# Copying a gather table in even pieces, its lower half right behind the upper, and using it a round earlier

## What was changed

A piece of copy whose end holds the 1025th row of its quarter is now two transfers: an even one and one of a single row. All four quarters are copied in pieces of 256 rows, the upper two first and the lower two right behind them, all issued before round 0's loop on the queue's engine; before, the lower half went in 16 pieces of 128 rows, one in each step of rounds 1 and 2, each after that step's sum. APART falls from 32 to 24, so tiles 24 to 31, gathered in round 2, take q = 0 and 1 as whole rows from comb_lo.

```diff
-COPY_HIGH = [(q, n) for q in (2, 3) for n in range(4)]
-COPY_LOW = {(n, k): (n - 1, k) for n in (1, 2) for k in range(8)}
-APART = 4 * STEPS
-PIECES = [8, 8, 4, 4]
+COPY_ORDER = [(q, n) for q in (2, 3, 0, 1) for n in range(4)]
+APART = 3 * STEPS
+PIECES = [4, 4, 4, 4]
...
             def copy_rows(q, n):
 
-                w = VOCAB // PIECES[q]
-                rows = slice((VOCAB + 1) * q + w * n, (VOCAB + 1) * q + (w * n + w if n < PIECES[q] - 1 else VOCAB + 1))
-                if q < 2:
-                    sp.dma_start(comb_lo[rows, 0:VOCAB], tok_wt[rows, :]).then_inc(s_cw[q], 16)
-                else:
-                    sp.dma_start(comb_hi[rows.start - HALF:rows.stop - HALF, 0:VOCAB], tok_wt[rows, :]).then_inc(s_cw[q], 16)
-
-            for q, n in COPY_HIGH:
+                w, base = VOCAB // PIECES[q], (VOCAB + 1) * q
+                parts = [slice(base + w * n, base + w * n + w)]
+                if n == PIECES[q] - 1:
+                    parts.append(slice(base + VOCAB, base + VOCAB + 1))
+                for rows in parts:
+                    if q < 2:
+                        sp.dma_start(comb_lo[rows, 0:VOCAB], tok_wt[rows, :]).then_inc(s_cw[q], 16)
+                    else:
+                        sp.dma_start(comb_hi[rows.start - HALF:rows.stop - HALF, 0:VOCAB], tok_wt[rows, :]).then_inc(s_cw[q], 16)
+
+            for q, n in COPY_ORDER:
                 copy_rows(q, n)
 
             def body(r):
                 for k in range(r.steps()):
-                    if (r.n, k) in COPY_LOW:
-                        sp.wait_ge(e_h2, STEPS * (r.p - 1) + k + 1)
-                        copy_rows(*COPY_LOW[(r.n, k)])
...
             for q in range(ORDER):
-                sp.wait_ge(s_cw[q], 16 * PIECES[q])
+                sp.wait_ge(s_cw[q], 16 * (PIECES[q] + 1))
...
                 for n in (0, 1) if q < 2 else (2, 3):
-                    pool.wait_ge(s_cw[n], 16 * PIECES[n])
+                    pool.wait_ge(s_cw[n], 16 * (PIECES[n] + 1))
...
-                        if part == T and r.n in (1, 2):
+                        if part == T and r.n == 1:
                             for t, q in r.gathers(k, E):
                                 if q < 2 and 2 * STEPS <= t < APART:
                                     projected(t, q)
```

## What the kernel has to compute

```python
Wt = W.T.reshape(order, vocab + 1, vocab)      # order 4, vocab 1024: 4100 rows of 1024 floats
logits = b
for k in range(order):
    logits = logits + Wt[k][x[..., k]]
...
h = tok(x)                                      # (16, 512, 1024)
h = h + attn(layernorm(h))                      # in: 1024 -> 128, four layers, out: 128 -> 1024
h = h + ffn(layernorm(h))                       # 1024 -> 1024 dense, plus 16 low-rank updates
```

## Baseline

| what | value |
|---|---|
| time, median of 3 runs | 1704.46 us (1701.95 to 1710.28) |
| the profiled execution's own time | 1705.83 us |
| its span in the trace | 1704.0 us |
| TensorE busy | 1522.0 us (89%) |
| VectorE busy | 1340.5 us (79%) |
| GpSimd busy | 966.8 us (57%) |
| gathers from tok_wt, GpSimd | 96, 159.5 us |
| gathers from comb_hi, GpSimd | 96, 154.6 us |
| gathers from comb_lo, GpSimd | 64, 111.0 us |
| comb_hi<-tok_wt copies | 6 of 1024 KB, 2 of 1028 KB |
| comb_lo<-tok_wt copies of 512 KB | 14 |
| HBM read and written | 192.68 and 54.55 MB |

### One profiled run, no edit

One profiled execution on the slowest core, in us unless ns is written; L12 is line 12 of the kernel. 1 busy time (PEld: TensorE's weight loads), 2 busy tenths in 40 slices (PEclk: granted clock), 3 DMA queues, 4 the chain that ended last, 5 costly groups with the idle time before them and its releaser, 6 DMA issues.

```text
span 1704.0 us, 21349 instructions
## 1 busy us (share of the span) xinstructions
PE 1522.0 (89%) x6963; PEld 786.0 (46%) x6963; DVE 1340.5 (79%) x3224; ACT 529.1 (31%) x714; POOL 966.8 (57%) x989
## 2 busy tenths in 40 slices
PE   3378877877998899899998999999999999999999
PEld 3344443333544455445544554445444554455454
DVE  7545476786888788798889889988998899888443
ACT  3222232242333333233333333333343333222200
POOL 5724476646786778756675667566656664222000
PEclk8689988988999999999999999999999999999999
DMA  9985997536886678847784778476848782000001
GB/s 226 226 282 186 272 265 150 138 76 132 170 165 134 128 159 163 160 96 145 141 154 91 146 138 160 89 155 136 161 86 156 142 154 57 32 25 26 32 38 50
DMA packets 87162, 231.82 MB, mean 136 GB/s; under 512 B 9216, under 2 KB 23816, under 8 KB 86156
## 3 DMA queue, kind: packets, MB, share of 16 engines
q0 software_dynamic: 43776, 147.87, 49.6%
q1 hardware_dynamic: 41548, 79.45, 13.0%
q10 hardware_dynamic: 1728, 3.15, 0.5%
HBM read 192.68 MB, written 54.55 MB: 145 GB/s over the span
## 4 chain that ended last, share of the span: by engine, by line
PE 53%; DVE 13%; POOL 12%; DMA 10%; issue 7%; ACT 3%; another core or an unknown queue 0%; SPq 0%; POOLq 0%; DVEq 0%; ACTq 0%
PE FO L933 9%; PE FO L935 9%; PE FO L934 9%; PE TF L951 8%; POOL G L440 4%; DMA G<-comb_hi,idx_hi 3%; DMA G<-tok_wt,idx_sb 2%; PE FW L757 2%; PE TF L757 2%; PE TC L757 2%; DMA G<-tok_w 2%; PE FO L808 2%; ACT fg L714 2%; POOL conv L556 2%; PE F1a L854 2%
## 5 line engine op out<-in xcount | busy, mean ns | idle before, releaser
L933 PE MATMUL FO<-we,ezT 128*128 128x512 f16 x1024 | 391.2, 382 | 0.0
L934 PE MATMUL FO<-we,ezT 128*128 128x512 f16 x1024 | 390.7, 382 | 0.0
L935 PE MATMUL FO<-we,ezT 128*128 128x512 f16 x1024 | 390.4, 381 | 0.0
L951 PE MATMUL TF<-fg,w 128*128 128x512 f32 x512 | 241.3, 594 | 0.0
L440 POOL DMA_INDIRECT G<-tok_wt,idx_sb x96 | 159.5, 1661 | 63.8 <-DMA G<-tok_wt,idx_sb 42.3
L440 POOL DMA_INDIRECT G<-comb_hi,idx_hi x96 | 154.6, 1610 | 66.3 <-DMA G<-comb_hi,idx_hi 32.2
L660 ACT ACTIVATE conv<-TC,par 128x512 f32<-128x512 f32 x64 | 49.8, 778 | 440.6 <-PE TC L757 440.6
L1370 DVE TENSOR_TENSOR_SCAN conv<-sm,conv 128x512 f32<-128x512 f32 x128 | 174.0, 1399 | 9.8 <-POOL conv L556 9.5
L935 PEld LDWEIGHTS FO<-we,ezT 128*128 128x128 f16 x1024 | 100.8, 98 | 122.7 <-issue 3.3
L714 ACT ACTIVATE fg<-F1a,b1p,sm 128x512 f32<-128x512 f32 x128 | 99.7, 779 | 183.4 <-PE F1a L856 183.0
L934 PEld LDWEIGHTS FO<-we,ezT 128*128 128x128 f16 x1024 | 100.9, 99 | 103.4 <-issue 2.8
(11 more groups left out here) (234 smaller groups left out, 2962.4 us busy)
## 6 DMA issues: line engine op xcount, KB each, us to landing
out<-AR SPq DMA_DIRECT2D x58, 256.0 KB, 4.8
out<-oh SPq DMA_DIRECT2D x58, 256.0 KB, 5.3
we<-tok_w SPq DMA_DIRECT2D x8, 1024.0 KB, 16.7
G<-tok_w SPq DMA_DIRECT2D x8, 1024.0 KB, 15.8
comb_lo<-tok_wt SPq DMA_DIRECT2D x14, 512.0 KB
comb_hi<-tok_wt SPq DMA_DIRECT2D x6, 1024.0 KB
we<-ffn_wt SPq DMA_DIRECT2D x4, 1024.0 KB, 7.8
comb_hi<-tok_wt SPq DMA_DIRECT2D x2, 1028.0 KB
```

The costliest lines, as they stand in the source:

```text
L933: mm(FO[:, o], zh, we[:, v, 0, o], start=v == 0, stop=False)
L934: mm(FO[:, o], zh, we[:, v, 1, o], start=False, stop=False)
L935: last = mm(FO[:, o], zl, we[:, v, 0, o], start=False, stop=v == VC - 1)
L951: return mm(TF[:, :], w2[:, Lf, c, :], fg[:, c, :], start=c == 0, stop=c == FC - 1)
```

## A guess before measuring

TensorE was taken to set the pace mid-round, with engines waiting for GpSimd's gathers at the turns of rounds 1 and 2. The sum 1704.5 - 7 - 10.6 + 2 - 1 gave about 1688 us, range 1680 to 1698.

## Measured

The kernel now needs 1.2% less time.

The changed kernel takes 1685.62 us (median of 4 runs, 1680.73 to 1687.23), the kernel before 1705.16 us in the same session (4 runs, 1701.95 to 1710.28). The ratio is 0.9882, 95% interval 0.9864 to 0.9900: about 20 us less.

A forecast was written before the change was run, and what follows sets the result against it.

The forecast's parts named there:

- First term: At the first gather from comb_hi in round 1: splitting the 257-row pieces ends GpSimd's wait for the copy, 7 us less.
- Second term: In round 2: 16 separate ptab gathers on GpSimd go away, so it becomes like round 3, 10.6 us less.
- Third term: At the turn of round 1: taking the copy pieces out of rounds 1 and 2 may give back 1 us.
- Fourth term: At the first gathers of round 1: the lower half's copy, about 335 to 370 us, meets them, 2 us more.
- The way to the other side: Round 1's first three steps: half-rate copies past 400 us delay gathers up to 10 us; about 1715 us, slower: chance 0.03.

## Looking back

### Why the prediction was right, and where its steps were not

The forecast was 1688 us, with 1680 to 1698 as its range; 1685.62 us was measured. The direction, the size and the place (the turns of rounds 1 and 2, where engines wait for GpSimd) were right. But of the four terms the second was credited to the wrong cause for about half of it, the third had the wrong reason, and the fourth the wrong place.

**The main cause is the splitting of the odd copy pieces.** With the split alone put into the kernel before, it took 1688.6 us against 1706.1: 17.5 us less by the medians, 7.5 to 16.2 by the interval of the ratio (0.9905 to 0.9956), of a gain of 19.5. With all of the change but the split it took 1731.2 us. Of the other parts, the earlier use of the table gave 6 to 9 us, and the copy in one go took some 4 to 5 back. While a piece of 257 rows was under way alone the DMA moved 21 to 28 GB/s, where with even pieces and gathers together it moved 250 and more. Two such pieces stretched the copy of the upper half to about 392 us, and GpSimd stood 8.22 us before its first gather from that table. The Trainium skill, page DMA: Bandwidth & Descriptors, section on why a DMA increments its semaphore by 16, gives the rule: a DMA runs on the largest number of engines up to 16 that divides its slowest dimension. 257 is prime, which leaves one. The trace agrees: with a piece of 257 rows alone under way, the copy queue took 6.4% of the 16 engines' time at 26 GB/s, and one sixteenth is 6.25%. By the same rule 129 rows, 3 times 43, go on three, and the trace has 18.6%, at 78 GB/s. A run that cut the pieces as 248 and 9 rows also bears it out: it took 1688.65 us and had no slow stretch, though 16 divides neither.

**First term, 7 us less for the wait at the first gather from comb_hi: right.** The gather went from 393.02 to 386.53 us, and seen from the first sum of round 1 it came 7.5 us earlier (34.0 instead of 41.5). With only the upper half's pieces split the kernel took 1697.7 us, ratio 0.9957: about 7 us. Two details were off. What now holds the gather is GpSimd's own gather just before it, which it follows after 0.30 us, and not the landing of the earlier one from ptab; both come to about 386. And the first slow piece had also held up round 0, for which the sum had no term: with only the upper half split, the median landing of the gathers from 250 to 335 us fell from 10.8 to 6.3 us and the first sum of round 1 came 3.5 us earlier. That the other engines stood still too during the wait was claimed from rows that do not show it, but it holds. From 388 to 392 us of the kernel before (PE, PEld, DVE, ACT, POOL busy, then PEclk, DMA share, GB/s):

```profile
388.00:392.00 4.00, 0.00 (x0) 0.00 (x0) 0.00 (x0) 0.00 (x0) 0.00 (x0) 0.62 0.17 33
```

**Second term, 10.6 us less in round 2 for the 16 gathers saved: the size right, the cause half wrong.** Round 2 fell by 11.2 us, to 172.3. But the difference between rounds 2 and 3 was not made by the gathers alone. The lower half had two odd pieces as well, 129 rows each, issued in the last step of rounds 1 and 2. Each held up the gathers at the turn: a gather waited 4.28 us for the one before it on its tile, and 1.14 us once the piece was split. With the split alone round 2 took 178.3 us, 5.2 less than before, still with every separate gather in it: 3.5 at the turn and 1.7 in a step that the kernel before was granted 0.93 of the clock in and this one 1.00. The table then gave the other 6.0. With all of the change but the table, round 2 took 181.5 us, so that the table's share there is 9; between the two lies one step at a granted clock of 0.88 or 1.00, 3 us longer or shorter. The size came out by luck: the same change happened to take the odd piece out of round 2 as well. I had compared two rounds and credited their whole difference to the one thing in the diff that I had priced.

**Third term, 1 us less at the turn of round 1 for taking the copy out: too small, and for the wrong reason.** In the changed kernel that turn shrank from 36.2 to 34.2 us, 2 us. With the split alone, and all the lower pieces still in the rounds, it shrank to 33.4 us; with only the upper half's pieces split it stayed at 37.0. It was the odd piece that cost, not copying as such. Moving the lower pieces back into round 1 with the change otherwise as it was took 1681.5 us, no slower than the changed kernel's 1685.6.

**Fourth term, 2 us more because the lower half, from 335 to 370 us, meets the first gathers of round 1: the sign right, the place wrong.** I took the end of the upper copy's fast part, near 335 us, as its natural end. It had been held back by its first odd piece, behind which one issue took 72.4 us. Free of it, both halves were over by 335 us, and there was no copy left to meet the gathers of round 1. The copy met the gathers of round 0 instead. Their median landing from 250 to 335 us was 10.8 us, against 6.2 with the lower half copied in the steps of round 1, and the first sum of round 1 came at 352.5 us instead of 348.1. Against the kernel before, where the slow piece had held these gathers up as much (10.8 us too), this is 1.0 us later; against the kernels with the split and no copy in one go (348.0 to 349.1) it is 3.4 to 4.5.

**The way to the other side**, about 1715 us by copies running past 400 us beside the gathers, did not come in the changed kernel, since the split let them end early. Without the split it did. The gathers from comb_hi between 250 and 560 us landed in 13.0 us by the median instead of 6.9, and round 1 up to its last sum took 11.0 us more than in the changed kernel. Then it went further, by a road that the prediction did not have, to 1731.2 us. The queue that was stuck behind the slow pieces also carries the output. One output write took 40.1 us to issue and landed 54.6 us after its start, and VectorE, whose buffer it had to free, waited 29.1 us.

What stays open is how much of the table's 6 to 9 us and of the split's share in round 2 is clock, and whether the lower half in round 1 is really 4 us faster than in one go: their intervals, 0.9848 to 0.9883 and 0.9864 to 0.9900, overlap, and the two weren't run in one session.

### What to carry to other kernels

Look at the row count of every plain copy. Splitting two transfers of 257 rows into 256 and 1 was worth about 7 us here, and moving the 8 MB of the lower half into one go was worth nothing. A stretch in which the DMA moves a sixteenth to a tenth of its usual rate while somebody waits for a copy is the sign of it, and an issue that takes tens of microseconds is another.

Before a difference between two rounds is put down to the one instruction that tells them apart, list everything that runs in one and not in the other, the transfers that nobody waits for too.

### What the hardware showed that I had not expected

A slow transfer blocks the engine that issues behind it. In the kernel before, with a piece of 257 rows ahead, one issue took 72.4 us where the median is 0.7; in the changed kernel without the split one took 93.1 us, and an output write of 256 KB took 40.1 us to issue instead of 0.3, behind a copy that it has nothing to do with but the queue.

A transfer of 516 KB in 129 rows that nobody waited for, on three engines by its share of 18.6%, delayed gathers from another queue: their median landing, of two gathers each, was 8.5 us (from tok_wt) and 7.2 us (from ptab) with it, and 6.8 and 5.3 with the same rows as 128 and 1. A single row split off cost nothing that could be seen at the turn: it landed 5.4 us after issue.
